# A graph layer with its skip bias as one more TensorE product per node row tile, and y summed in place of x

## The chip, the core and the metric

One NeuronCore of a Trainium2 chip runs the whole kernel. The metric is device time in microseconds (us). The engines are TensorE (PE, with its weight loads as PEld), VectorE (DVE), ScalarE (ACT), GpSimd (POOL) and SyncE (SP); each takes its own instructions strictly in program order and waits on semaphores that the others raise.

## The reference, cut to what matters

A pre-norm graph attention layer over 50000 nodes of 256 features and 12500 edges sorted by destination, 8 heads of 32:

```python
h = jnp.maximum(_layernorm(x, axis=-1), 0.0)
q, k, v = h @ Wq + bq, h @ Wk + bk, h @ Wv + bv      # split in 8 heads of 32
e = edge_attr @ We
k_j, v_j, q_i = k[src] + e, v[src] + e, q[dst]
alpha = jnp.sum(q_i * k_j, axis=-1) / jnp.sqrt(jnp.float32(C))
alpha = segment_softmax(alpha, dst)                   # maximum and sum over the edges of a destination
out = segment_sum(v_j * alpha[:, :, None], dst)
x = x + out + h @ Ws + bs
```

## The kernel before

**Tiles.** There are 98 node tiles of 512 rows (128 partitions of 4 rows, the last one smaller) and 98 edge tiles of 128 edges, and step `n` of every engine's loop works on node tile `n` and edge tile `n` together. For all nodes the kernel writes `x + h @ Ws + bs`; rows that are the destination of an edge are computed again in the edge half, with attention, and scattered over them later.

**Node half of a step.** SP loads `x_in` (ring of `AHEAD` = 3 buffers). DVE takes row statistics two steps ahead (`bn`), POOL turns the variances into `rstd` by a power, DVE forms `shift`, ACT writes `normed` (scale, shift, relu). PE transposes it a pair of row tiles at a time into `ps_hT`; ACT copies that out as `hT_high` rounded to fp32r and DVE takes the rest, `hT_low`. PE then multiplies: per row tile two chunks of `hT_high` by the high and the low part of `Ws` and two of `hT_low` by the high part, six products of 256 columns into `ps_y` (`node_products`, L1170 and L1175). The bias does not go through PE here: POOL adds `bs_all`, the bias copied to all partitions, to the whole tile of x (`x_and_bias`, L531) in one of two buffers `x_bs`. DVE adds `ps_y` to that (`y_add`, L903, two pairs a step) and SP stores it.

**Edge half.** POOL gathers the rows of source, destination and edge attributes of tile `n + 3` by three indirect DMAs (`gather`, L511), which the next use of a buffer must wait for: it waits until DVE has written `final` of the tile that used it last (`skip_and_x`, L918). Query, skip, key and value come from products of 512 columns with their biases as one more product of `ones2` and `bias2` (two rows, high and low part, the rest zero). Ten steps behind, DVE compares the destinations of a tile with each other (`segments`, L942, the mask `same`), weighs the values (`weighted`, L950), PE sums them by the mask (L1223) and DVE adds the sums to `final` (L957). One step later POOL scatters the tile to the output (`scatter`, L521). Every seventh step and the one after it DVE also runs maxima and sums of scores over seven edge tiles (L965 to L987).

**Order.** It is written by hand as one `step(n)` per engine. POOL's is: add of x and bias, three gathers, `rstd`, scatter. DVE's is mask, `eT_low`, `weighted`, edge statistics, `final` (L918), `hT_low` of the first pair, node statistics, `var_eps`, `qk`, values, `hT_low` of the second pair, [maxima or sums], first `y_add`, scores, `hT_edge_low`, `shift`, second `y_add`, `final` (L957). PE's is query and skip, transposes of the first pair, key and value, transposes of the second pair, products of the first pair, edge transposes, products of the second pair, segment sums, attribute transposes.

Of the kernel before, what the change touches and what calls it, by code (L numbers as in the profile page):

```python
# [30 lines left out]
def build(nc, x, src, dst, edge_attr, Wq, bq, Wk, bk, Wv, bv, We, Ws, bs, out):  # L31
# [30 lines left out]
    AHEAD = 3  # L62
    NEG = -3.0e38
# [10 lines left out]
    with ctx:  # L74
# [9 lines left out]
        def ring(name):  # L84
            return [sem(f"{name}{r}") for r in range(AHEAD)]
# [10 lines left out]
        bias2 = sb("bias2", [P, 3 * D], F32R)  # L96
        bs_all = sb("bs_all", [P, D])
# [36 lines left out]
        end_keys = sb("end_keys", [H, TILES, 2])  # L134
# [7 lines left out]
        x_in = [sb(f"x_in{r}", [P, JT, D]) for r in range(AHEAD)]  # L142
        x_bs = [sb(f"x_bs{u}", [P, JT, D]) for u in range(2)]
# [4 lines left out]
        x_edge = [sb(f"x_edge{r}", [P, 2, D]) for r in range(AHEAD)]  # L148
        e_in = [sb(f"e_in{r}", [P, D]) for r in range(AHEAD)]
# [22 lines left out]
        run_sum = sb("run_sum", [GH, P])  # L172
        seg_sum = sb("seg_sum", [GH, P])
        share = sb("share", [GH, P])
# [15 lines left out]
        def staged(slot):  # L190
            return x_bs[slot // JT][:, slot % JT, :]

        def bank(name):
# [20 lines left out]
        given_qs = x_bs[0][:, :, :].rearrange("p j d -> p (j d)").rearrange("p (c n) -> p c n", c=KC)  # L214
        given_kv = x_bs[1][:, :, :].rearrange("p j d -> p (j d)").rearrange("p (c n) -> p c n", c=KC)
# [9 lines left out]
        bias_low_k = weighted[0:1, :].bitcast(F32R)  # L225
        limit = final[:, TILES - 2, 0:TILES]
# [3 lines left out]
            .rearrange("p a d -> p (a d)").rearrange("p (g e) -> p g e", e=P)  # L230
        end_rows = [x_in[0][0:TILES, e, :] for e in range(2)]
# [18 lines left out]
        s_bias = sem("biases_loaded")  # L250
# [28 lines left out]
        s_x = ring("x_arrived")  # L279
        s_row = sem2("dst_row_arrived")  # L280
        s_gath = ring("gathered")
        s_store = sem2("y_stored")
        s_bn = sem("bn_ready")
        s_var = sem("var_eps_ready")
        s_rstd = sem("rstd_ready")
# [15 lines left out]
        s_xbs = sem("x_bs_ready")  # L301
# [76 lines left out]
        def _(sp):  # L378
            def load_x(n):
                r = n % AHEAD  # L380
                if n == FULL:
                    sp.dma_start(x_in[r][0:RP, 0:RJ, :], x_rest).then_inc(s_x[r], 16)
                else:
                    sp.dma_start(x_in[r][:, :, :], x_groups[n]).then_inc(s_x[r], 16)
# [5 lines left out]
            def store_y(n):  # L390
                u = n % 2
                if n == FULL:
                    sp.dma_start(out_rest, x_bs[u][0:RP, 0:RJ, :]).then_inc(s_store[u], 16)
                else:
                    sp.dma_start(out_groups[n], x_bs[u][:, :, :]).then_inc(s_store[u], 16)
# [70 lines left out]
            sp.wait_ge(s_normed[1], TILES)  # L466
            sp.wait_ge(s_xbs, TILES)
# [10 lines left out]
        def _(pool):  # L478
# [17 lines left out]
            pool.wait_ge(s_bias, 16)  # L496

            def rstd_of(n):
                pool.wait_ge(s_var, n + 1)
                wait(pool, s_normed[1], n + 1 - AHEAD)  # L500
# [3 lines left out]
            def gather(n):  # L504
                r = n % AHEAD
# [10 lines left out]
            def scatter(m, stored):  # L516

                for u in range(2):
                    wait(pool, s_store[u], 16 * ((stored + 1 - u) // 2))
# [6 lines left out]
            def x_and_bias(n):  # L526
                r, u = n % AHEAD, n % 2
                p, j = nodes(n == FULL)
                pool.wait_ge(s_x[r], 16 * (n // AHEAD + 1))
                wait(pool, s_store[u], 16 * (n // 2))  # L530
                pool.tensor_tensor(x_bs[u][0:p, 0:j, :], x_in[r][0:p, 0:j, :],  # L531
                                   bs_all[0:p, :].unsqueeze(1).to_broadcast([p, j, D]), ALU.add)\
                    .then_inc(s_xbs, 1)

            def step(n):
                x_and_bias(n)
# [29 lines left out]
            pool.wait_ge(s_w_low, 3)  # L566
# [28 lines left out]
        def _(act):  # L595
            act.dma_start(bs_all[:, :], bs.partition_broadcast(P)).then_inc(s_bias, 16)
# [9 lines left out]

            def turned_scores(b):
                act.wait_ge(s_alphaT, b + 1)
                wait(act, s_below, b)
# [9 lines left out]
            def shares(b):  # L619
                act.wait_ge(s_share_T, b + 1)  # L620
                wait(act, s_weighted, (b - 1) * GT)
                act.activation(att[b % 2][:, :], ps_att, ACT.Copy).then_inc(s_att, 1)
                act.wait_ge(s_seg_sum, b + 1)
                act.activation(ends_of[:, b, 2:4], seg_sum[:, 0:P:P - 1], ACT.Copy).then_inc(s_end_sum, 1)

            def normalise_edges(n):
                r = n % AHEAD
                act.wait_ge(s_shift, n + 1)
                wait(act, s_edgeT, n)
                for k in range(2):  # L630
                    done = act.activation(edge_normed[:, k, :], x_edge[r][:, k, :], ACT.Relu,  # L631
# [3 lines left out]
            def normalise_node(n, j):  # L635
                r = n % AHEAD
                p, rows = nodes(n == FULL)
                act.wait_ge(s_shift, n + 1)
                wait(act, s_nodeT[j // 2], n)
                done = act.activation(normed[0:p, j, :], x_in[r][0:p, j, :], ACT.Relu,  # L640
# [4 lines left out]
            def edge_hT(n):  # L645
                act.wait_ge(s_edgeT, n + 1)
                wait(act, s_src, n)
# [4 lines left out]
            def attr_T(n):  # L652
                act.wait_ge(s_eT, n + 1)
                wait(act, s_kv, n)
# [3 lines left out]
            def node_hT(n, pair):  # L658
                act.wait_ge(s_nodeT[pair], n + 1)
                wait(act, s_mm[pair], n)  # L660
# [43 lines left out]
            act.dma_start(bias2[1:2, 2 * D:3 * D].bitcast(F32), bias_low_k.bitcast(F32)).then_inc(s_bias2, 16)  # L704
            act.wait_ge(s_w_low, 3)
# [14 lines left out]
        def _(dve):  # L720
# [595 lines left out]
```

## Time and profile before

| what | value |
|---|---|
| three runs | 1197.53, 1198.39, 1198.4 us (median 1198.39) |
| profiled execution, its own time | 1198.83 us |
| its span, first to last instruction | 1197.0 us |
| instructions | 20058 |
| mean granted TensorE clock | 0.934 |
| busy: PE, PEld | 948.4, 830.7 us |
| busy: DVE, ACT, POOL | 1045.6, 552.3, 775.0 us |
| DMA | 161.39 MB, mean 135 GB/s |

Busy time is time with an instruction under way, a stalled one too. The time of an execution is its span and a little around it.

### The profile page before, as it was taken

How to read it: one execution, taken by the hardware profiler on the slowest of the kernel's cores; microseconds unless marked ns; L12 is line 12 of the kernel's file. 1: busy time of each engine (PE TensorE's matmuls, PEld its weight loads, DVE VectorE, ACT ScalarE, POOL GpSimd, SP SyncE). 2: the span in 40 equal slices, each digit the busy share in tenths (PEclk: the TensorE clock that was granted, in tenths of full speed). 3: DMA queues.
4: the chain of work that ended last, by engine and by line, in shares of the span. 5: the costliest groups of instructions: out<-in, count | busy, mean ns of one | idle time of the engine just before them, and what ended most of it. 6: DMA issues, size and time to landing. Idle time of an engine off the chain costs nothing.

```text
span 1197.0 us, 20058 instructions
## 1 busy us (share of the span) xinstructions
PE 948.4 (79%) x5916; PEld 830.7 (69%) x5916; DVE 1045.6 (87%) x1935; ACT 552.3 (46%) x1166; POOL 775.0 (65%) x606
## 2 busy tenths in 40 slices
PE   0588788888888878888888888887888878888862
PEld 0477677777777767777777777776777767777740
DVE  3698899999899999998998899998999989989952
ACT  1355555454544454545544444454455445454510
POOL 3566667667667667676676666766767666676621
PEclk9999899899999998999999999999899989999975
DMA  5244443443444444434444344444444434444322
GB/s 136 81 130 143 146 145 132 136 147 120 157 142 137 150 137 139 154 121 160 150 140 143 134 141 143 136 156 138 141 155 141 142 115 159 140 154 138 108 75 31
DMA packets 67129, 161.39 MB, mean 135 GB/s; under 512 B 13966, under 2 KB 29670, under 8 KB 67022
## 3 DMA queue, kind: packets, MB, share of 16 engines
q1 hardware_dynamic: 46502, 109.77, 27.2%
q0 software_dynamic: 18864, 48.88, 13.5%
q10 hardware_dynamic: 1656, 1.45, 0.4%
q8 instruction: 50, 0.82, 0.3%
q14 instruction: 57, 0.47, 0.1%
HBM read 98.17 MB, written 64.31 MB: 136 GB/s over the span
## 4 chain that ended last, share of the span: by engine, by line
issue 35%; DVE 30%; PE 18%; POOL 11%; DMA 1%; ACT 1%; DVEq 1%; SPq 1%; POOLq 0%; ACTq 0%
PE ps_y L1170 7%; POOL rstd L501 5%; DVE bn L873 4%; POOL e_in L511 4%; DVE hT_low L862 3%; PE ps_y L1175 3%; DVE weighted L950 3%; DVE final L957 3%; DVE final L918 3%; DVE eT_low L912 2%; PE ps_hT L1158 2%; PE ps_sums L1223 2%; DVE shift L892 2%; DVE bn L881 2%; PE ps_hT_edge L1130 2%
## 5 line engine op out<-in xcount | busy, mean ns | idle before, releaser
L511 POOL DMA_INDIRECT x_edge<-in_x,tile_rows x196 | 201.8, 1030 | 314.5 <-DVE final L918 255.1
L531 POOL TENSOR_TENSOR x_bs<-x_in,bs_all 128x1024 f32<-128x1024 f32 x98 | 234.4, 2392 | 3.6 <-DMA out_rows<-x_bs 0.9
L1170 PE MATMUL ps_y<-w_qs_high,hT_high 128*128 128x256 f32 (+1 forms) x782 | 236.5, 322 | 0.0
L640 ACT ACTIVATE normed<-x_in,shift,rstd 128x256 f32<-128x256 f32 x391 | 221.0, 590 | 0.0
L1170 PE MATMUL ps_y<-w_qs_low,hT_high 128*128 128x256 f32 (+1 forms) x782 | 217.6, 299 | 0.0
L1158 PE MATMUL ps_hT<-ident,normed 128*128 128x128 f32 (+1 forms) x782 | 124.3, 283 | 115.7 <-DVE hT_low L862 115.7
L942 DVE TENSOR_SCALAR same<-dst_row,dst_col 128x128 f32<-128x128 f32 x98 | 194.8, 1988 | 0.0
L1158 PEld LDWEIGHTS ps_hT<-ident,normed 128*128 128x128 f32 (+1 forms) x782 | 92.3, 143 | 145.5 <-issue 101.9
L663 ACT ACTIVATE hT_high<-ps_hT 128x512 fp32r<-128x512 f32 x196 | 115.5, 589 | 135.8 <-PE ps_hT L1158 135.6
L1175 PE MATMUL ps_y<-w_qs_high,hT_low 128*128 128x256 f32 (+1 forms) x782 | 166.9, 298 | 0.0
L1170 PEld LDWEIGHTS ps_y<-w_qs_low,hT_high 128*128 128x128 f32 (+1 forms) x782 | 164.3, 210 | 0.0
L1170 PEld LDWEIGHTS ps_y<-w_qs_high,hT_high 128*128 128x128 f32 (+1 forms) x782 | 164.2, 210 | 0.0
L631 ACT ACTIVATE edge_normed<-x_edge,shift,rstd 128x256 f32<-128x256 f32 x196 | 106.9, 593 | 107.2 <-DVE shift L892 106.3
L903 DVE TENSOR_TENSOR x_bs<-ps_y,x_bs 128x512 f32<-128x512 f32 x196 | 133.9, 683 | 14.7 <-PE ps_y L1175 13.6
L501 POOL TENSOR_TENSOR rstd<-var_eps,minus_half 128x6 f32<-128x6 f32 x98 | 134.9, 1376 | 8.5 <-DVE var_eps L885 6.1
L862 DVE TENSOR_TENSOR hT_low<-ps_hT,hT_high 128x512 fp32r<-128x512 f32 x196 | 132.9, 678 | 5.8 <-ACT hT_high L663 5.8
L1175 PEld LDWEIGHTS ps_y<-w_qs_high,hT_low 128*128 128x128 f32 (+1 forms) x782 | 132.1, 208 | 0.0
L521 POOL DMA_INDIRECT out_rows<-final,tile_rows x98 | 101.8, 1039 | 44.9 <-DVE final L957 19.6
L881 DVE BATCH_NORM_STATS2 bn<-x_in 128x6 f32<-128x512 f32 x196 | 127.2, 689 | 0.0
L892 DVE SCALAR_TENSOR_TENSOR shift<-bn,rstd 128x6 f32<-128x6 f32 x98 | 71.2, 727 | 56.1 <-POOL rstd L501 56.0
L511 POOL DMA_INDIRECT e_in<-in_edge_attr,tile_rows x98 | 97.9, 999 | 29.9 <-issue 29.9
L655 ACT ACTIVATE eT_high<-ps_e 128x256 fp32r<-128x256 f32 x98 | 37.9, 387 | 141.4 <-PE ps_e L1147 141.4
(150 smaller groups left out, 1966.4 us busy)
## 6 DMA issues: line engine op xcount, KB each, us to landing
x_in<-in_x SPq DMA_DIRECT2D x97, 512.0 KB, 4.4
out_rows<-x_bs SPq DMA_DIRECT2D x97, 512.0 KB, 3.0
dst_row<-dst_table SPq DMA_DIRECT2D x98, 64.0 KB, 3.5
x_edge<-in_x,tile_rows POOLq DMA_INDIRECT x196
e_in<-in_edge_attr,tile_rows POOLq DMA_INDIRECT x98
out_rows<-final,tile_rows POOLq DMA_INDIRECT x98, 3.6
final<-dst_table SPq DMA_DIRECT2D x7, 56.0 KB
x_in<-in_x SPq DMA_DIRECT2D x1, 336.0 KB, 3.9
```

Of the source, the lines that this page charges most:

```text
L501: pool.tensor_tensor(rstd[n % AHEAD][:, :], var_eps[:, :], minus_half[:, :], ALU.pow)\
L511: pool.indirect_dma_start(out=to, out_offset=None, in_=table[:, :], in_offset=bass.IndirectOffsetOnAxis(ap=tile_rows[:, n, k:k + 1], axis= ...
L531: pool.tensor_tensor(x_bs[u][0:p, 0:j, :], x_in[r][0:p, 0:j, :], bs_all[0:p, :].unsqueeze(1).to_broadcast([p, j, D]), ALU.add)\
L640: done = act.activation(normed[0:p, j, :], x_in[r][0:p, j, :], ACT.Relu, scale=rstd[r][0:p, 2 + j:3 + j], bias=shift[r][0:p, 2 + j:3 + j])
L663: act.activation(hT[pair][:, 0:count, :, 0:p], ps_hT[:, :].rearrange("a (t c p) -> a t c p", t=2, c=KC)[:, 0:count, :, 0:p], ACT.Copy).the ...
L862: dve.tensor_tensor(hT_low[pair][:, 0:count, :, 0:p], ps_hT[:, :].rearrange("a (t c p) -> a t c p", t=2, c=KC)[:, 0:count, :, 0:p], hT[pai ...
L881: dve.bn_stats(bn[n % 2][0:p, 2 + 2 * k:4 + 2 * k, :].rearrange("p r s -> p (r s)"), in_turn(x_in[r][0:p, 2 * k:2 * k + 2, :])).then_inc(s ...
L903: dve.tensor_tensor(x_bs[u][0:p, at, :], ps_y[pair][0:p, 0:count * D].rearrange("p (t d) -> p t d", d=D), x_bs[u][0:p, at, :], ALU.add).th ...
L942: dve.tensor_scalar(same[m % 2][:, :], dst_row[m % 2][:, :], dst_col[:, m + 1:m + 2], None, ALU.is_equal).then_inc(s_same, 1)
L1158: done = pe.transpose(ps_hT[:, at:at + p], normed[0:p, 2 * pair + k, chunk(c)], ident[0:p, 0:p])
L1170: pe.matmul(at, hT[pair][:, k, c, 0:p], w_qs[part][:, c, D:2 * D], start=c == 0 and part == 0, stop=False)
L1175: done = pe.matmul(at, hT_low[pair][:, k, c, 0:p], w_qs[0][:, c, D:2 * D], start=False, stop=c == KC - 1)
```

## The change

The bias of the node rows moves to PE: `node_products` gets a seventh product per row tile, `ones2` by the fourth quarter of `bias2`, which is now 1024 wide and holds `bs` as well (one more rounding, one more subtraction and one more small DMA ahead of the loop). `x_and_bias`, `bs_all` and `x_bs` are gone. `y_add` sums `ps_y` onto `x_in` itself, SP stores from there, and the ring of `x_in` has 5 buffers (`XR`). SP loads tile `n + 3` once the store of tile `n - 2` has landed, and counts the stores for POOL (`s_stored`). The rings of gathered edge rows have 4 buffers (`ER`), so a gather waits for `final` of one tile earlier. The mask takes two tensor operands, the column being broadcast, in place of one tensor and a scalar operand. Waits that other waits imply are left out on all engines; some small buffers share memory.

```diff
     AHEAD = 3
+    ER = AHEAD + 1
+
+    XR = AHEAD + 2
...
             def step(n):
                 if n >= BEHIND:
                     next_row(n - BEHIND)
+                if n >= STORED:
+                    sp.wait_ge(s_store[n % 2], 16 * (n // 2))
+                    sp.sem_inc(s_stored, 1)
                 if n + AHEAD < TILES:
-                    sp.wait_ge(s_normed[1], n + 1)
-                    sp.wait_ge(s_xbs, n + 1)
+                    if n < XR - AHEAD:
+                        sp.wait_ge(s_w_low, 3)
                     load_x(n + AHEAD)
...
             def gather(n):
-                r = n % AHEAD
-                wait(pool, s_part, n + 1 - AHEAD)
-                wait(pool, s_edge_normed, n + 1 - AHEAD)
-                wait(pool, s_eT, n + 1 - AHEAD)
+                r = n % ER
+                wait(pool, s_part, n + 1 - ER)
...
-            def x_and_bias(n):
-                r, u = n % AHEAD, n % 2
-                p, j = nodes(n == FULL)
-                pool.wait_ge(s_x[r], 16 * (n // AHEAD + 1))
-                wait(pool, s_store[u], 16 * (n // 2))
-                pool.tensor_tensor(x_bs[u][0:p, 0:j, :], x_in[r][0:p, 0:j, :],
...
             def y_add(n, pair):
...
-                dve.tensor_tensor(x_bs[u][0:p, at, :],
-                                  ps_y[pair][0:p, 0:count * D].rearrange("p (t d) -> p t d", d=D),
-                                  x_bs[u][0:p, at, :], ALU.add).then_inc(s_y[pair], 1)
+                rows = x_in[n % XR][0:p, 2 * pair:2 * pair + count, :]
+                dve.tensor_tensor(rows, ps_y[pair][0:p, 0:count * D].rearrange("p (t d) -> p t d", d=D),
+                                  rows, ALU.add).then_inc(s_y[pair], 1)
...
                 dve.wait_ge(s_row[m % 2], 16 * (m // 2 + 1))
-                wait(dve, s_sums, m - 1)
-                dve.tensor_scalar(same[m % 2][:, :], dst_row[m % 2][:, :], dst_col[:, m + 1:m + 2], None,
-                                  ALU.is_equal).then_inc(s_same, 1)
+                dve.tensor_tensor(same[m % 2][:, :], dst_row[m % 2][:, :],
+                                  dst_col[:, m + 1:m + 2].to_broadcast([P, P]), ALU.is_equal).then_inc(s_same, 1)
...
                     for c in range(KC):
-                        done = pe.matmul(at, hT_low[pair][:, k, c, 0:p], w_qs[0][:, c, D:2 * D],
-                                         start=False, stop=c == KC - 1)
+                        pe.matmul(at, hT_low[pair][:, k, c, 0:p], w_qs[0][:, c, D:2 * D],
+                                  start=False, stop=False)
+                    done = pe.matmul(at, ones2[:, 0:p], bias2[:, 3 * D:4 * D], start=False, stop=True)
                 done.then_inc(s_mm[pair], 1)
```

On POOL, one step of the loop's steady part before, from the add of one tile on (`x_edge` and `e_in` are the gathered rows):

```order
L531 TENSOR_TENSOR x_bs<-x_in,bs_all 128x1024 [waits y_stored1,x_arrived0]
L511 DMA x_edge<-in_x,tile_rows 128x256 [waits edge_attr_transposed,edge_normed_ready,final_part_ready]
L511 DMA x_edge<-in_x,tile_rows 128x256
L511 DMA e_in<-in_edge_attr,tile_rows 128x256
L501 TENSOR_TENSOR rstd<-var_eps,minus_half 128x6 [waits normed_pair_ready1,var_eps_ready]
L521 DMA out_rows<-final,tile_rows 50000x256 [waits final_ready,y_stored1,y_stored0]
```

The same place on POOL in the changed kernel:

```order
L510 DMA x_edge<-in_x,tile_rows 128x256 [waits final_part_ready]
L510 DMA x_edge<-in_x,tile_rows 128x256
L510 DMA e_in<-in_edge_attr,tile_rows 128x256
L502 TENSOR_TENSOR rstd<-var_eps,minus_half 128x6 [waits var_eps_ready]
L523 DMA out_rows<-final,tile_rows 50000x256 [waits final_ready,node_tiles_stored]
```

The add is gone, the order of the rest is the same, and the scatter waits for SP's count instead of the stores themselves.

On DVE, the turn from one step to the next before, from the statistics' `shift` to the weighing of values:

```order
L892 SCALAR_TENSOR_TENSOR shift1<-bn0,rstd1 128x6 [waits normed_pair_ready1,rstd_ready]
L903 TENSOR_TENSOR x_bs0<-ps_y1,x_bs0 128x512 [waits x_bs_ready,node_products_done1]
L957 TENSOR_TENSOR final<-final,ps_sums 128x256 [waits final_part_ready,sums_done]
L942 TENSOR_SCALAR same1<-dst_row1,dst_col 128x128 [waits sums_done,dst_row_arrived1]
L912 TENSOR_TENSOR eT_low<-ps_e,eT_high 128x256 [waits eT_high_ready]
L950 TENSOR_TENSOR weighted<-v_ring,att1 128x256 [waits sums_done,att_ready,v_ready]
```

The same place on DVE in the changed kernel:

```order
L871 SCALAR_TENSOR_TENSOR shift0<-bn0,rstd0 128x6 [waits rstd_ready]
L880 TENSOR_TENSOR x_in4<-ps_y1,x_in4 128x512 [waits node_products_done1]
L928 TENSOR_TENSOR final<-final,ps_sums 128x256 [waits sums_done]
L915 TENSOR_TENSOR same1<-dst_row1,dst_col 128x128 [waits dst_row_arrived1]
L888 TENSOR_TENSOR eT_low<-ps_e,eT_high 128x256 [waits eT_high_ready]
L922 TENSOR_TENSOR weighted<-v_ring,att1 128x256
```

Nothing changes its place on DVE: the mask still follows `shift`, which waits for POOL's `rstd`; the mask has another form, and the sums go to `x_in`.

On PE, the end of the first pair's products in the changed kernel, where the two rows with `bias2` are new:

```order
L1142 MATMUL ps_y0<-w_qs_high,hT_low0 128x256 x2
L1144 MATMUL ps_y0<-bias2,ones2 128x256
L1137 MATMUL ps_y0<-w_qs_high,hT_high0 128x256
L1137 MATMUL ps_y0<-w_qs_low,hT_high0 128x256
L1137 MATMUL ps_y0<-w_qs_high,hT_high0 128x256
L1137 MATMUL ps_y0<-w_qs_low,hT_high0 128x256
L1142 MATMUL ps_y0<-w_qs_high,hT_low0 128x256 x2
L1144 MATMUL ps_y0<-bias2,ones2 128x256
L1097 MATMUL ps_hT_edge<-ident,edge_normed 128x128 [waits edge_normed_ready]
```

The second pair gets two such rows as well, four a step and 391 in all; the rest of PE's order is as it was.

## Rows read from the trace of the kernel before

**Rows 1.** The page's chain that ended last: shares of the span.
```profile
issue 35%; DVE 30%; PE 18%; POOL 11%; DMA 1%; ACT 1%; DVEq 1%; SPq 1%; POOLq 0%; ACTq 0%
```

**Rows 2.** Chain that ended last, 628 to 642 us: start, duration, work.
```profile
629.01 0.41 DVE eT_low L912
...
630.37 0.33 DVE final L918
...
640.23 0.41 DVE eT_low L912
```

**Rows 3.** Timeline of POOL, same stretch: start, duration, instruction, idle before and releaser.
```profile
637.81 2.41 POOL L531 TENSOR_TENSOR x_bs<-x_in,bs_all 128x1024 f32<-128x1024 f32 x1
642.71 1.05 POOL L511 DMA_INDIRECT x_edge<-in_x,tile_rows  x1 [2.49 <-DVE final L918]
...
647.95 1.05 POOL L521 DMA_INDIRECT out_rows<-final,tile_rows  x1 [0.20 <-issue]
```

**Rows 4.** Timeline of DVE, same stretch.
```profile
636.56 0.17 DVE L892 SCALAR_TENSOR_TENSOR shift<-bn,rstd 128x6 f32<-128x6 f32 x1 [1.07 <-POOL rstd L501]
...
637.58 2.73 DVE L942 TENSOR_SCALAR same<-dst_row,dst_col 128x128 f32<-128x128 f32 x1
```

**Rows 5.** Line L942 over the whole run: nanoseconds, minimum/median/maximum.
```profile
L942 DVE TENSOR_SCALAR same<-dst_row,dst_col x98: 271/2557/2739, 151.5 to 1172.0; 128x128 f32<-128x128 f32 x98
```

**Rows 6.** Groups by line: count, busy us, mean ns, idle before.
```profile
L942 DVE TENSOR_SCALAR same<-dst_row,dst_col 128x128 f32<-128x128 f32 x98 | 194.8, 1988 | 0.0
...
L892 DVE SCALAR_TENSOR_TENSOR shift<-bn,rstd 128x6 f32<-128x6 f32 x98 | 71.2, 727 | 56.1 <-POOL rstd L501 56.0
```

**Rows 7.** Timeline of PE, the same stretch.
```profile
631.44 0.63 PE L1158 MATMUL ps_hT<-ident,normed 128*128 128x128 f32 x4 [0.93 <-DVE hT_low L862]
...
639.21 0.28 PE L1204 MATMUL ps_kv<-bias,ones 128*128 128x256 f32 x1
639.32 0.28 PE L1212 MATMUL ps_kv<-w_e_high,eT_high 128*128 128x256 f32 x1
...
639.67 0.28 PE L1212 MATMUL ps_kv<-w_e_low,eT_high 128*128 128x256 f32 x1
640.70 0.50 PE L1215 MATMUL ps_kv<-w_e_high,eT_low 128*128 128x256 f32 x2 [0.75 <-DVE eT_low L912]
```

**Rows 8.** Timeline, a step with maxima and one with sums over seven tiles.
```profile
599.17 0.41 DVE L965 TENSOR_TENSOR_SCAN run_max<-brk,alphaT 56x128 f32<-56x128 f32 x1
...
600.06 0.28 DVE L972 TENSOR_TENSOR expd<-alphaT,seg_max 56x128 f32<-56x128 f32 x1
...
610.38 0.41 DVE L979 TENSOR_TENSOR_SCAN run_sum<-keep,expd 56x128 f32<-56x128 f32 x1
...
611.66 1.36 POOL L501 TENSOR_TENSOR rstd<-var_eps,minus_half 128x6 f32<-128x6 f32 x1
...
612.25 0.28 DVE L987 TENSOR_TENSOR share<-expd,run_sum 56x128 f32<-56x128 f32 x1
```

**Rows 9.** Timeline of PE: the first product of step 0 and of step 97.
```profile
40.59 0.77 PE L1184 MATMUL ps_qs<-w_qs_high,hT_edge_high 128*128 128x512 f32 x1 [0.35 <-ACT hT_edge_high L648]
...
1139.84 0.48 PE L1184 MATMUL ps_qs<-w_qs_high,hT_edge_high 128*128 128x512 f32 x1
```

**Rows 10.** Who waited for whom: us in total, times, longest us.
```profile
PE ps_hT L1158 <- DVE hT_low L862: 115.7, 93, 1.5
```

**Rows 11.** Stretches: us; busy PE, PEld, DVE, ACT, POOL; granted clock, DMA share, GB/s.
```profile
589.40:620.10 30.70, 25.20 (x163) 21.46 (x162) 30.02 (x57) 15.66 (x36) 20.36 (x15) 1.00 0.41 133
620.10:623.60 3.50, 3.40 (x16) 3.43 (x17) 2.60 (x6) 1.57 (x3) 2.74 (x3) 0.51 0.69 210
...
145.00:1139.00 994.00, 835.45 (x5282) 740.29 (x5281) 914.93 (x1666) 489.69 (x1036) 680.19 (x518) 0.95 0.43 141
```

**Rows 12.** DMA issues: KB each, median us from issue to landing.
```profile
x_in<-in_x SPq DMA_DIRECT2D x97, 512.0 KB, 4.4
out_rows<-x_bs SPq DMA_DIRECT2D x97, 512.0 KB, 3.0
```

More of the change, by code:

```diff
@@ L82, in sem2, with ring @@
             return [sem(f"{name}{u}") for u in range(2)]
-        def ring(name):
-            return [sem(f"{name}{r}") for r in range(AHEAD)]
+        def ring(name, size=AHEAD):
+            return [sem(f"{name}{r}") for r in range(size)]
         w_e = [sb(f"w_e_{part}", [P, KC, D], F32R) for part in ("high", "low")]
@@ L140, in build @@
         scatter_rows = sb("scatter_rows", [P, TILES], I32)
-        x_in = [sb(f"x_in{r}", [P, JT, D]) for r in range(AHEAD)]
-        x_bs = [sb(f"x_bs{u}", [P, JT, D]) for u in range(2)]
+        x_in = [sb(f"x_in{r}", [P, JT, D]) for r in range(XR)]
         normed = sb("normed", [P, JT, D])
@@ L146, in build @@
         hT_low = [sb(f"hT_low{j}", [P, 2, KC, P], F32R) for j in range(2)]
-        x_edge = [sb(f"x_edge{r}", [P, 2, D]) for r in range(AHEAD)]
-        e_in = [sb(f"e_in{r}", [P, D]) for r in range(AHEAD)]
+        x_edge = [sb(f"x_edge{r}", [P, 2, D]) for r in range(ER)]
+        e_in = [sb(f"e_in{r}", [P, D]) for r in range(ER)]
         dst_row = [sb(f"dst_row{u}", [P, P]) for u in range(2)]
@@ L190, in staged @@
         def staged(slot):
-            return x_bs[slot // JT][:, slot % JT, :]
+            return x_in[AHEAD + slot // JT][:, slot % JT, :]
         def bank(name):
@@ L284, in build @@
         s_var = sem("var_eps_ready")
+        s_stored = sem("node_tiles_stored")
         s_rstd = sem("rstd_ready")
@@ L465, in _ @@
             by_head = ends_table.rearrange("(t h) c -> h t c", h=H)
-            sp.wait_ge(s_normed[1], TILES)
-            sp.wait_ge(s_xbs, TILES)
+            for u in range(2):
+                sp.wait_ge(s_store[u], 16 * (TILES // 2))
             with nc.allow_non_contiguous_dma(reason="maxima and sums of the tiles' ends by head, once"):
@@ L516, in scatter @@
             def scatter(m, stored):
-                for u in range(2):
-                    wait(pool, s_store[u], 16 * ((stored + 1 - u) // 2))
+                if stored < TILES:
+                    pool.wait_ge(s_stored, stored)
+                else:
+                    for u in range(2):
+                        pool.wait_ge(s_store[u], 16 * (TILES // 2))
                 pool.wait_ge(s_final, m + 1)
@@ L860, in low_of_node_hT @@
                 dve.wait_ge(s_hT[pair], n + 1)
-                wait(dve, s_mm[pair], n)
                 dve.tensor_tensor(hT_low[pair][:, 0:count, :, 0:p],
@@ L932, in scores @@
                 dve.wait_ge(s_qk, n + 1)
-                wait(dve, s_alphaT, n // GT - 1)
+                if n % GT == 0:
+                    wait(dve, s_alphaT, n // GT - 1)
                 at = n % GT * H
@@ L1152, in node_transposes @@
                 pe.wait_ge(s_normed[pair], n + 1)
-                wait(pe, s_hT[1 - pair], n + pair)
                 wait(pe, s_hT_low_nodes[1 - pair], n + pair)
@@ L1163, in node_products @@
                 p, tiles = nodes(n == FULL)
-                pe.wait_ge(s_hT[pair], n + 1)
-                wait(pe, s_y[pair], n)
+                if pair:
+                    pe.wait_ge(s_hT[pair], n + 1)
                 for k in range(min(2, tiles - 2 * pair)):
```

106 lines of the change are left out of this document (33 added, 73 removed).

## The prediction, made before the changed kernel had run

> **What bounds the kernel now.** Start with the shares of the chain that ended last: DVE 30%, PE 18%, POOL 11%, and 35% "issue", time in which nothing seems to be waited for [rows 1]. No engine owns the chain, so the next view is the chain itself in a stretch of ordinary steps, in order of time. There it comes back to the same instruction: `eT_low` starts at 629.01 and at 640.23, so a step takes 11.22 us [rows 2], close to the mean over the whole loop, (1139.84 - 40.59) / 97 = 11.33 us [rows 9].
>
> The POOL timeline of the same stretch tells what makes up the 11.22. From the first gather (642.71) to the end of the scatter (647.95 + 1.05 = 649.00) POOL works 6.29 us. The add of x and bias takes 2.41 more. Then POOL stands 2.49 us and is released by `final`, L918 of DVE [rows 3]. 6.29 + 2.41 + 2.49 = 11.19: the step is a loop through POOL, though POOL is far from always busy.
>
> Why does L918 come so late? The DVE timeline shows it: the mask starts at 637.58 and lasts 2.73 us, to 640.31, while POOL's add runs from 637.81 to 640.22 [rows 3, 4]. Over the run the mask takes 0.27 us at best and 2.56 us in the median [rows 5], so this is no calculation but a stall that ends with POOL's add. `shift`, whose ordinary length is 0.17 us [rows 4], has a mean of 0.73 [rows 6]: in the steps where it meets the add, it is the one held. So POOL's add is followed by DVE's `eT_low` to L918 (629.01 to 630.37 and its own 0.3), and only then can POOL gather: the two engines take turns. That is the "issue" of the chain.
>
> The busy shares hide this, because a held instruction counts as busy. PE shows the consequence: it waits for `hT_low` of DVE 93 times, 115.7 us in all [rows 10].
>
> **The add and the mask.** Removed: 98 adds on POOL. What the adds cost DVE is worked out from the groups: 98 x (1.99 - 0.28) = 168 us in the mask and 98 x (0.73 - 0.17) = 55 us in `shift` [rows 4 to 6], together 223 us or 2.3 us a step.
>
> The new form of the mask is not in the trace. Below, it costs the 0.27 us of the old form at its best; the nearest row is a subtraction of two tensors of 128 elements at 0.28 us [rows 5, 8]; above, it could be held by another POOL instruction (a rival below). I take 0.28.
>
> The Trainium skill (SBUF — State Buffer, section "SBUF: two separate sides") has a rule that speaks against this: a DVE instruction with two SBUF inputs also shares its read port with GpSimd, and whichever comes second is blocked for the whole of the other's instruction if that one reads SBUF. The held `shift`, which has two such inputs, agrees. But `share`, with two inputs of the same kind, starts at 612.25 inside the `rstd` that POOL runs from 611.66 to 613.02, and takes 0.28 us all the same [rows 8]. By the rule it would have waited until 613.02.
>
> DVE after: from `eT_low` at 629.01 to the mask at 637.58 an ordinary step takes 8.57 us, of which 1.07 are idle for `rstd` [rows 2, 4]; with an unheld mask 8.57 - 1.07 + 0.28 = 7.78 us. Of every seven steps one has maxima (599.17 to 600.34, 1.17 us) and one sums (610.38 to 612.53, 2.15 us) [rows 8], 3.32 / 7 = 0.47 a step: 8.25 us on average.
>
> POOL after: 6.29 us a step. Its loop with DVE is cut twice, as the add is gone and the gather waits for `final` of one tile earlier. The longer ring by itself I price at nothing: with 6.29 us of work POOL has 2.7 us to spare in a step of 9, and that slack covers the old wait too; without it the wait of 2.49 would return.
>
> **The product on PE.** PE's stream can be read unstalled here: from the transposes at 631.44 to the last high product of the attributes at 639.67 nothing waits, 8.23 us; that product and the two low ones add 3 x 0.11. That is 8.56 us a step. The price of the new product is read from one of the same form, `bias` by `ones` with 256 columns: its successor starts 0.11 us later (639.21 to 639.32) although its row says 0.28 [rows 7]. So four cost 0.44 us a step, on PE's own path, and PE needs **9.00 us**. Bounds: 0 if PE still waits at each turn, and 4 x 0.28 = 1.1 if nothing overlapped; the spacing of the same product decides for 0.44.
>
> PE at 9.00 is then longer than DVE at 8.25 and POOL at 6.29: the bound moves to PE.
>
> **Small edits.** `y_add` keeps its size, only its operand moves. The longer `bias2` adds two small DVE instructions and a DMA ahead of the loop; I count 1 us, as if nothing hid it, by rows of 0.3 to 0.4 us for such instructions [rows 8]. Implied waits left out: DVE's own sequencer holds 1% of the chain [rows 1], 12 us at the most; as queued instructions cover it, I take 0. SP's new wait for a store stands ahead of the next load and store on its queue: a store lands 3.0 us after its issue [rows 12] and is asked for a step later, so nothing is behind. POOL's scatter now waits for SP's count, with the next gathers behind it, inside POOL's 2.7 us of slack.
>
> **The sum.** PE's 9.00 holds where DVE keeps up. In the two steps of seven with extra work DVE needs 8.95 and 9.93 us, and PE waits for it. Between nothing (the slack of the others absorbs it) and 0.47 a step (all of it shows) I take half, 0.24: a step of 9.24 us.
>
> - Before the first product of step 0: 40.6 us [rows 9], and 1 us.
> - 97 steps of 9.24: 896 us.
> - From the first product of step 97 to the end: 1197.0 - 1139.84 = 57.2 us, of which the change touches nothing that is long.
>
> Together 995 us of span, 997 with the 1.8 us between span (1197.0) and execution (1198.83); the median of the runs shown is 0.4 below the profiled execution: **996 us**. Its own range is 965 (no extra, and some of the sequencer's time) to 1030 (all 0.47, and 0.1 a step of hand-offs).
>
> **Rivals.**
>
> *The slow clock stays.* From 145 to 1139 us the granted clock is 0.95, so a tenth of that time, 99 us, runs at 1.2 and not 2.4 GHz; one such stretch is 620.10 to 623.60, after 30.7 us in which PE was busy for 25.2 [rows 11]. Each stretches PE's work to at most double, so it costs up to 50 us. My sum has none, since it reads PE at the full clock and expects the waits that precede these stretches to go. If they came as often per microsecond, 5% of 896 us is 45 us: about 1041. For it: a busy PE still waits in two steps of seven. Against: PE would be streaming 97% of the time.
>
> *PE goes on waiting for DVE.* PE waits 115.7 us for `hT_low` [rows 10], 1.2 us a step. If the order on DVE, not the stall, makes `hT_low` late, most stays: 0.9 a step beyond what I counted would give 87 us more, 1083; half of it 1040. For it: L862 sits behind five instructions that wait for others. Against: DVE loses 2.3 us ahead of it in most steps.
>
> *The mask is still held.* By `rstd`, 1.36 us [rows 8], in each step: DVE then needs 8.25 + 1.36 = 9.61 us and becomes the bound, (9.61 - 9.24) x 97 = 36 us more, 1032. This is what the port rule above would give. Against it stand `share`, and the order: the mask follows `shift`, which waits for `rstd` to end.
>
> *Slower than before.* A buffer of `x_in` now lives from its load to the landing of y: load 4.4 us, about 2.6 steps from statistics to sum, store 3.0 us, and SP's issues of about 0.4 each [rows 12], within a ring of 5 steps. So 2.4 steps must hold 8.2 us, and the ring binds only below 3.4 us a step. To bring the step above 11.33, the two landings would have to grow from 7.4 to about 26 us. DMA engines are busy 43% now [rows 11] and move the same bytes in 0.82 of the time, so about 53%: far from it.
>
> **Chances.** My sum 0.63, slow clock 0.13, PE waiting 0.13, mask held 0.05, below 965 us (the extra work all absorbed and the waits' time gained too) 0.03, slower 0.02, and 0.01 for no change, within 0.2%, which is about what a measurement of this kernel can tell apart. Faster by more than that: 0.97. For 8 in 10 the range goes from 960 to 1075; it leaves out the upper half of PE's waiting, the slow case and little below.
>
> **What would show it.** The mask at 0.28 us with minimum and median alike, `shift` at 0.17; POOL near 6.3 us a step, mostly waiting for `var_eps` now, no longer for L918; L1144, the new product, 391 times at a spacing of 0.11; steps of 9.0 us with a longer pair in every seven; PE's waits for `hT_low` a fraction of 115.7; granted clock near 1 in the loop. I am wrong if PE still idles a microsecond or more in ordinary steps, if the mask's median stays above a microsecond, or if the low clock comes back every 30 us.

## The result, and the profile after

| | before | after |
|---|---|---|
| median of the runs | 1198.39 us (1197.53 to 1199.99, 4 runs) | 987.19 us (986.64 to 987.35, 4 runs) |
| span of the profiled execution | 1197.0 us | 985.5 us |

The ratio is 0.8236, with a 95% interval of 0.8221 to 0.8250. The forecast was 996 us, 0.9% above the measured time and inside its range. Two of the terms of its sum were off in opposite directions.

The page after, busy time by engine and the chain that ended last, answers to [rows 1]:

```profile
PE 913.7 (93%) x6307; PEld 828.7 (84%) x6307; DVE 838.1 (85%) x1936; ACT 552.0 (56%) x1166; POOL 542.7 (55%) x508
...
PE 92%; DVE 2%; DMA 2%; issue 1%; POOL 1%; ACT 1%; SPq 0%; DVEq 0%; POOLq 0%; ACTq 0%
```

The chain that belonged to nobody (35% "issue", 30% DVE, 18% PE) now belongs to PE with 92%. DVE is as busy as ever by its share, 85%, and hardly on the chain.

The groups of the mask and of `shift` (count, busy us and mean ns, idle before) answer to [rows 6]; then each line over the whole run, ns minimum/median/maximum, as in [rows 5]:

```profile
L915 DVE TENSOR_TENSOR same<-dst_row,dst_col 128x128 f32<-128x128 f32 x98 | 28.3, 289 | 0.0
L871 DVE SCALAR_TENSOR_TENSOR shift<-bn,rstd 128x6 f32<-128x6 f32 x98 | 15.9, 162 | 5.8 <-POOL rstd L502 5.8
```

```profile
L915 DVE TENSOR_TENSOR same<-dst_row,dst_col x98: 276/284/343, 129.7 to 960.1; 128x128 f32<-128x128 f32 x98
L871 DVE SCALAR_TENSOR_TENSOR shift<-bn,rstd x98: 146/156/232, 35.8 to 917.7; 128x6 f32<-128x6 f32 x98
```

No mask is held any more, and no `shift`: together 44.2 us instead of 266.0, so DVE got back 221.8 us where 223 were counted.

PE's timeline (start, duration), first from the transposes of one step to the same transposes of the next, with the new product between, then the first product of steps 0 and 97, which answers to [rows 9]:

```profile
601.47 0.60 PE L1125 MATMUL ps_hT<-ident,normed 128*128 128x128 f32 x4
...
602.63 0.28 PE L1144 MATMUL ps_y<-bias,ones 128*128 128x256 f32 x1
602.75 0.28 PE L1137 MATMUL ps_y<-w_qs_high,hT_high 128*128 128x256 f32 x1
...
610.58 0.49 PE L1125 MATMUL ps_hT<-ident,normed 128*128 128x128 f32 x3
```

```profile
39.11 0.76 PE L1152 MATMUL ps_qs<-w_qs_high,hT_edge_high 128*128 128x512 f32 x1 [0.35 <-ACT hT_edge_high L634]
...
927.64 0.48 PE L1152 MATMUL ps_qs<-w_qs_high,hT_edge_high 128*128 128x512 f32 x1
```

An ordinary step takes 610.58 - 601.47 = 9.11 us, and no row in it shows PE idle. Over the 97 steps the mean is (927.64 - 39.11) / 97 = 9.16 us. The product's successor starts 0.12 us after it.

POOL, one step, which answers to [rows 3], and what it waited for in all (us, times, longest):

```profile
602.31 1.36 POOL L502 TENSOR_TENSOR rstd<-var_eps,minus_half 128x6 f32<-128x6 f32 x1 [2.53 <-DVE var_eps L865]
...
607.88 1.00 POOL L510 DMA_INDIRECT e_in<-in_edge_attr,tile_rows  x1 [0.30 <-issue]
611.43 1.36 POOL L502 TENSOR_TENSOR rstd<-var_eps,minus_half 128x6 f32<-128x6 f32 x1 [2.55 <-DVE var_eps L865]
```

```profile
POOL rstd L502 <- DVE var_eps L865: 261.6, 97, 6.5
```

POOL works from 602.31 to 608.88 and then stands for 2.55 us. It still waits over a quarter of each step, but now because it is early: DVE waits for its `rstd` 5.8 us in the whole run. PE's waits for `hT_low` (115.7 us in [rows 10]) have left the list. The window 100 to 940 us (busy time of PE, PEld, DVE, ACT, POOL; granted clock, DMA share, GB/s) shows the clock at the upper level, 2.4 GHz, throughout, against 0.95 in [rows 11]:

```profile
100.00:940.00 840.00, 835.33 (x5851) 764.75 (x5849) 757.90 (x1737) 506.73 (x1078) 482.58 (x441) 1.00 0.54 172
```

### The profile page after: what moved, and what is told of

The parts are those of the page before. It is cut to its first block, busy times and chain, and to the rows that moved or that the text cites. A ratio compares the mean times of both kernels' runs of the same rounds, so it can differ in the third digit from the quotient of the medians.

```text
span 985.5 us, 17562 instructions
## 1 busy us (share of the span) xinstructions
PE 913.7 (93%) x6307; PEld 828.7 (84%) x6307; DVE 838.1 (85%) x1936; ACT 552.0 (56%) x1166; POOL 542.7 (55%) x508
## 4 chain that ended last, share of the span: by engine, by line
PE 92%; DVE 2%; DMA 2%; issue 1%; POOL 1%; ACT 1%; SPq 0%; DVEq 0%; POOLq 0%; ACTq 0%
PE ps_y L1137 19%; PE ps_y L1142 9%; PE ps_qs L1152 9%; PE ps_kv L1152 9%; PE ps_hT L1125 9%; PE ps_sums L1184 5%; PE ps_qs L1157 5%; PE ps_y L1144 5%; PE ps_kv L1175 5%; PE ps_kv L1157 5%; PE ps_hT_edge L1097 4%; PE ps_kv L1178 2%; PE ps_qs L1162 2%; PE ps_e L1115 2%; PE ps_kv L1167 1%
## 5 line engine op out<-in xcount | busy, mean ns | idle before, releaser
L1137 PE MATMUL ps_y<-w_qs_high,hT_high 128*128 128x256 f32 (+1 forms) x782 | 218.5, 302 | 0.0
L1137 PE MATMUL ps_y<-w_qs_low,hT_high 128*128 128x256 f32 (+1 forms) x782 | 202.3, 281 | 0.0
L880 DVE TENSOR_TENSOR x_in<-ps_y,x_in 128x512 f32<-128x512 f32 x196 | 134.4, 686 | 34.1 <-PE ps_y L1144 33.4
L1142 PE MATMUL ps_y<-w_qs_high,hT_low 128*128 128x256 f32 (+1 forms) x782 | 155.9, 281 | 0.0
L1137 PEld LDWEIGHTS ps_y<-w_qs_high,hT_high 128*128 128x128 f32 (+1 forms) x782 | 147.8, 189 | 0.0
L1137 PEld LDWEIGHTS ps_y<-w_qs_low,hT_high 128*128 128x128 f32 (+1 forms) x782 | 147.7, 189 | 0.0
L1142 PEld LDWEIGHTS ps_y<-w_qs_high,hT_low 128*128 128x128 f32 (+1 forms) x782 | 119.7, 188 | 0.0
L1144 PE MATMUL ps_y<-bias,ones 128*128 128x256 f32 x391 | 109.6, 280 | 0.0
L653 ACT ACTIVATE k_sb<-ps_kv 128x256 f32<-128x256 f32 x98 | 37.6, 384 | 109.4 <-PE ps_kv L1178 109.4
L1152 PE MATMUL ps_qs<-w_qs_high,hT_edge_high 128*128 128x512 f32 x196 | 86.1, 439 | 0.4 <-ACT hT_edge_high L634 0.4
```

Of the source, the lines that this page charges most:

```text
L880: dve.tensor_tensor(rows, ps_y[pair][0:p, 0:count * D].rearrange("p (t d) -> p t d", d=D), rows, ALU.add).then_inc(s_y[pair], 1)
L1137: pe.matmul(at, hT[pair][:, k, c, 0:p], w_qs[part][:, c, D:2 * D], start=c == 0 and part == 0, stop=False)
L1142: pe.matmul(at, hT_low[pair][:, k, c, 0:p], w_qs[0][:, c, D:2 * D], start=False, stop=False)
L1144: done = pe.matmul(at, ones2[:, 0:p], bias2[:, 3 * D:4 * D], start=False, stop=True)
L1152: pe.matmul(to, high[:, c, :], w[part][:, c, :], start=c == 0 and part == 0, stop=False)
```

## The experiments

Times are medians, with the ratio to the kernel before (median 1198.1 to 1198.5 us beside each group of runs) and its 95% interval. The theory: POOL's add holds DVE instructions that take two operands from SBUF, and that stall together with the gather's wait made the 11.2 us loop; once the add is gone, PE's stream is the bound. The rivals: the gain belongs to the new mask, to the longer ring, or to the waits left out.

**The mask alone.**

```diff
-                dve.tensor_scalar(same[m % 2][:, :], dst_row[m % 2][:, :], dst_col[:, m + 1:m + 2], None,
-                                  ALU.is_equal).then_inc(s_same, 1)
+                dve.tensor_tensor(same[m % 2][:, :], dst_row[m % 2][:, :],
+                                  dst_col[:, m + 1:m + 2].to_broadcast([P, P]), ALU.is_equal).then_inc(s_same, 1)
```

> The kernel before with the mask in its new form alone; the add on POOL stays. Theory: what holds the mask is the add on POOL and not the form of the mask, since `shift`, with two inputs from SBUF, was held as well. Then the new mask still has a median of about 2.5 us, POOL still waits about 2.5 us for `final` in each step, and the time is 1190 to 1205 us. Rival: only the old form with a scalar operand is held; the new one takes 0.28 us, DVE gains 1.7 us a step, `final` comes earlier, and with POOL's 6.29 + 2.41 = 8.70 us of work a step the time is 970 to 1080 us.

Measured: 1202.19 us, ratio 1.0044 (1.0029 to 1.0058). The new form, and then POOL's wait:

```profile
L942 DVE TENSOR_TENSOR same<-dst_row,dst_col x98: 275/2552/2805, 147.8 to 1172.2; 128x128 f32<-128x128 f32 x98
```

```profile
POOL x_edge L511 <- DVE final L918: 255.3, 93, 4.4
```

With two inputs the mask is held as with one and a scalar: median 2.55 us, [rows 5] had 2.56. The mask's form explains nothing of the gain.

**The longer gather ring alone.**

```diff
-            return [sem(f"{name}{r}") for r in range(AHEAD)]
+            return [sem(f"{name}{r}") for r in range(size)]
...
-                r = n % AHEAD
-                wait(pool, s_part, n + 1 - AHEAD)
+                r = n % ER
+                wait(pool, s_part, n + 1 - ER)
```

> The kernel before with a gather ring of four in place of three alone (three small buffers share memory with others to make room); add and mask are the old ones. Theory of the prediction: the loop through POOL is cut, as the gather waits for the tile before, but DVE still loses 2.3 us a step to the add: 8.25 + 2.3 = 10.55 us a step at least, 40.6 + 97 x 10.6 to 10.9 + 57.2 = 1125 to 1155 us. Rival 1: the wait of the gather was the whole limit and the held mask only filled idle time: 8.7 to 9.2 us a step, 945 to 990 us. Rival 2: the ring is worth nothing while the add stays: 1190 to 1200 us.

Measured: 1114.16 us, ratio 0.9310 (0.9291 to 0.9329), 11 us below the expected range. First `shift` and the mask over the run, then both engines in one step (POOL's timeline, then DVE's):

```profile
L892 DVE SCALAR_TENSOR_TENSOR shift<-bn,rstd x98: 143/2188/3133, 37.1 to 1043.5; 128x6 f32<-128x6 f32 x98
L942 DVE TENSOR_SCALAR same<-dst_row,dst_col x98: 271/348/382, 141.1 to 1085.3; 128x128 f32<-128x128 f32 x98
```

```profile
432.06 2.40 POOL L531 TENSOR_TENSOR x_bs<-x_in,bs_all 128x1024 f32<-128x1024 f32 x1
```

```profile
432.57 0.41 DVE L935 TENSOR_REDUCE alpha<-qk 128x8 f32<-128x256 f32 x1
433.03 0.69 DVE L853 TENSOR_TENSOR hT_edge_low<-ps_hT_edge,hT_edge_high 128x512 fp32r<-128x512 f32 x1
433.64 0.85 DVE L892 SCALAR_TENSOR_TENSOR shift<-bn,rstd 128x6 f32<-128x6 f32 x1
```

The gather no longer waits for `final`, and 84 us are gained. But the add only moved: it now meets `shift`, and that 0.15 us instruction lasts until the add ends (433.64 + 0.85 = 434.49 here, the add at 434.46; 2.2 us in the median step). The two DVE instructions ahead of it start and end inside the same add unhindered: `alpha` has one input, `hT_edge_low` takes one of its two from PSUM. The mask runs almost free (0.348 us in the median) without any change to it. So the add holds whichever instruction with two operands from SBUF it meets; once it also held `keep<-brk`, which reads one tensor from SBUF, for 2.35 us where 0.20 is usual.

POOL and DVE still take turns, by another way: POOL's `rstd` waits for DVE's `var_eps`, scatter and add follow, and DVE gets on when the add lets `shift` go.

```profile
POOL rstd L501 <- DVE var_eps L885: 157.5, 97, 4.9
```

The range was too high because it took 2.3 us a step for the hold. Here `shift` and the mask are busy for 146.6 + 31.6 us, where 98 x (0.17 + 0.28) would be 44.1: 134 us are lost in these two, 1.4 a step.

**Ring and mask, the add kept.** The two edits above together.

> The kernel before with both the longer gather ring and the new form of the mask, the add on POOL kept: about the change without its bias part. Theory: the same as with the ring alone within 1%, as the new mask is held as the old one was: 1125 to 1155 us. Rival: the new mask escapes the add, only `shift` is held (0.56 us a step): DVE needs about 8.8 us, POOL 8.7, PE 8.56, so about 9.0 us a step and 960 to 1000 us; the bias on TensorE would then not have been needed.

Measured: 1114.96 us, ratio 0.9320 (0.9299 to 0.9341), the same as with the ring alone. `shift` is held as there, 2.19 us in the median. So the longer ring and the new mask, without the bias part, are worth 83 us; the waits left out were not tried beside the add.

**The bias part alone.** The kernel after with the old mask, gather rings of three and the waits put back, for instance

```diff
-    ER = AHEAD + 1
+    ER = AHEAD
...
+                wait(pool, s_edge_normed, n + 1 - ER)
+                wait(pool, s_eT, n + 1 - ER)
```

> The change with only its bias part: the bias added by TensorE and y summed in place of x, with the old mask, gather rings of three and all the implied waits put back. Theory: the whole gain comes from the add that is gone, 985 to 1000 us; the old mask takes 0.27 us. Rival 1: the old mask is then held by `rstd` or by POOL's gathers, 1.0 to 1.4 us a step, 1010 to 1050 us. Rival 2: without the longer ring POOL waits for `final` again and the step is about 10 us, 1060 to 1080 us.

Measured: 987.38 us (987.16 to 988.52), ratio 0.8248 (0.8234 to 0.8262); the whole change has 0.8236 (0.8221 to 0.8250). POOL's waits and the old mask:

```profile
POOL x_edge L513 <- DVE final L910: 265.4, 90, 4.4
```

```profile
L935 DVE TENSOR_SCALAR same<-dst_row,dst_col x98: 270/281/379, 128.7 to 960.3; 128x128 f32<-128x128 f32 x98
```

The whole gain is there. POOL waits for `final` as long as before, 265.4 us against 255.1, and it costs nothing: the wait was the symptom of the loop, and with 2.41 us less work in it the loop is, as an estimate, 11.22 - 2.41 = 8.81 us long, shorter than PE's step. The longer ring and the waits left out are worth nothing that could be measured here, although the ring was worth 84 us as long as the add stood.

**A POOL instruction that reads nothing.** Ring and mask as above, with fills in place of the add.

```diff
-                pool.tensor_tensor(x_bs[u][0:p, 0:j, :], x_in[r][0:p, 0:j, :],
-                                   bs_all[0:p, :].unsqueeze(1).to_broadcast([p, j, D]), ALU.add)\
-                    .then_inc(s_xbs, 1)
+                for k in range(2):
+                    pool.memset(x_bs[u][0:p, 0:j, :], 0.0).then_inc(s_filled, 1)
+                    pool.wait_ge(s_filled, 2 * n + k + 1)
+                pool.memset(x_bs[u][0:p, 0:2, :], 0.0).then_inc(s_xbs, 1)
```

> The kernel before with the longer gather ring and the new mask, POOL's add replaced by three fills of the same buffer, about 2.5 us in all, which write it and read nothing (the node rows then lack x and the bias). Theory, by the rule on the read port (a DVE instruction that reads all its operands from SBUF waits for a POOL instruction that reads SBUF): the fills hold nothing, `shift` is at 0.15 to 0.25 us throughout, and the bound moves to TensorE at about 8.6 us a step, 940 to 985 us. Rival 1: any POOL instruction of a microsecond holds `shift`: mean 0.4 to 0.8 us, 1010 to 1060 us. Rival 2: the time with the add came from the order of POOL's work and not from the hold: within 1% of the 1115 us with the add.

Measured: 985.21 us, ratio 0.8221 (0.8204 to 0.8238). `shift` over the run; then POOL's timeline and DVE's in one step:

```profile
L894 DVE SCALAR_TENSOR_TENSOR shift<-bn,rstd x98: 142/166/177, 36.1 to 916.7; 128x6 f32<-128x6 f32 x98
```

```profile
602.16 1.37 POOL L502 TENSOR_TENSOR rstd<-var_eps,minus_half 128x6 f32<-128x6 f32 x1
...
604.78 1.99 POOL L533 MEMSET x_bs<- 128x1024 f32 x2
...
611.32 1.37 POOL L502 TENSOR_TENSOR rstd<-var_eps,minus_half 128x6 f32<-128x6 f32 x1
```

```profile
604.58 0.29 DVE L944 TENSOR_TENSOR same<-dst_row,dst_col 128x128 f32<-128x128 f32 x1
...
605.11 0.42 DVE L952 TENSOR_TENSOR weighted<-v_ring,att 128x256 f32<-128x256 f32 x1
```

`weighted`, with both inputs from SBUF, starts and ends inside the fills at its usual 0.42 us, and `shift` stays under 0.18, though here it ends before the fills begin. The mask starts inside POOL's scatter (603.73 to 604.78) and takes 0.29 us. Before, it began inside a scatter as well, 0.23 us ahead of the add's row [rows 3, 4], so the scatter is not what held it there. A busy POOL is then not enough to hold these instructions. The fills differ from the add in that they read nothing, but also in that they calculate nothing and are three instructions; which of these counts, and which of the add's two inputs, these runs don't separate. And there is one exception, in which a fill held an instruction that reads one tensor from SBUF (POOL's row, then DVE's):

```profile
107.08 1.95 POOL L533 MEMSET x_bs<- 128x1024 f32 x2
```

```profile
107.32 0.78 DVE L969 TENSOR_SCALAR keep<-brk 56x129 f32<-56x129 f32 x1
```

`keep` takes 0.20 us in the median; the only time that it starts inside a fill, it lasts to about the end of the first of the two, and the instruction behind it ends late with it. So two operands from SBUF against a POOL instruction that reads is not the only pair that collides.

The bound I named was wrong, though: the step is 611.32 - 602.16 = 9.16 us because POOL, with fills of 2.5 us, is busy or issuing all the time, and the chain is POOL's:

```profile
POOL 51%; issue 27%; PE 12%; DVE 4%; DMA 2%; POOLq 1%; ACT 1%; SPq 1%; DVEq 0%; ACTq 0%
```

The time matches that of the change by accident.

**The price of the product.** Left out, made twice, and made once with 512 columns:

```diff
-                    done = pe.matmul(at, ones2[:, 0:p], bias2[:, 3 * D:4 * D], start=False, stop=True)
```

> The kernel after without the product of bias and ones (the node rows then lack the bias bs). Theory: TensorE's stream is the bound and the product lies on it at its spacing of 0.117 us: 987 - 391 x 0.117 = 941 us; as DVE needs 8.95 and 9.93 us in two steps of seven, up to 0.2 us a step of waiting may return, so 940 to 962 us. Rival: the product fits into a wait of TensorE and the bound is elsewhere: 984 to 988 us.

```diff
+                    pe.matmul(at, ones2[:, 0:p], bias2[:, 3 * D:4 * D], start=False, stop=False)
```

> The kernel after with each product of bias and ones made twice (the node rows then hold the bias bs twice). Theory: every product adds its spacing, 987 + 391 x 0.117 = 1033 us, 1030 to 1038. Rival 1: 782 products of such a kind bring the slow clock back, which would give 1045 to 1085 us. Rival 2: there is slack on TensorE, and less than half of the 46 us shows: below 1010 us.

```diff
+                pe.matmul(ps_y[pair][0:p, 0:both * D].rearrange("p (t d) -> p t d", d=D), ones2[:, 0:p],
+                          bias2[:, 3 * D:4 * D].unsqueeze(1).to_broadcast([P, both, D]), start=True, stop=False)
```

> The kernel after with one product of bias and ones of 512 columns ahead of each pair of node row tiles, in place of two of 256 columns: 196 products in place of 391. Theory: the price goes by columns, since the 512-column product of the query's bias stands at a spacing of 0.24 us, twice the 0.12 of one with 256: 985 to 989 us, no change. Rival: half of the price is paid per instruction: 196 x 0.06 = 12 us less, 973 to 977 us.

Measured: 949.76 us without (ratio 0.7927, 0.7910 to 0.7943), 1031.51 us with two (0.8611, 0.8594 to 0.8628), 987.09 us with one of 512 columns (0.8236, 0.8225 to 0.8248). Two cost 44.3 us more than one, 391 x 0.113 us: PE's stream is the bound, without slack. Leaving it out gives only 37.4 us, because PE then catches up with DVE: of the 6.9 us that are missing, 6.0 are waits for `hT_edge_low`, 14 of them:

```profile
PE ps_qs L1156 <- DVE hT_edge_low L835: 6.0, 14, 0.8
```

The 512-column form changes nothing: the price goes by columns.

**Toward a faster version.** First the product for the key's bias is dropped, as the softmax doesn't need it:

```diff
-                pe.matmul(ps_kv[:, 0:D], ones2[:, :], bias2[:, 2 * D:3 * D], start=False, stop=False)\
-                    .then_inc(s_src, 1)
```

> The kernel after without the product that adds the key's bias bk, and without taking bk from the skip's bias: q times bk is the same for all edges of one node, so it falls out of the softmax, and the shares of a node add to 1, so the result is the reference's. Theory: with TensorE as the bound one product of 256 columns a step less is worth its spacing, 98 x 0.117 = 11.5 us: 974 to 978 us, faster than both kernels. Rival: the product stood in front of a wait for `eT`, which then takes its place: 985 to 988 us.

Measured: 976.80 us, ratio 0.8155 (0.8139 to 0.8171): 10.4 us below the kernel after, 98 x 0.106 us, and the fastest kernel that computes the whole reference, with the two that follow. These move small matmuls together:

```diff
                     edge_transposes(n + 1)
+                    attr_transposes(n + 1)
                 node_products(n, 1)
                 if n >= BEHIND:
                     segment_sums(n - BEHIND)
-                if n + 1 < TILES:
-                    attr_transposes(n + 1)
```

> The kernel without the key's bias (976.8 us), and with the transposes of the edge attributes moved up to stand right behind those of the edge rows. Theory: in the trace after, the second matmul behind each group of transposes comes 0.20 us (256 columns) or 0.32 us (512) after the first, where the spacing is 0.12 or 0.23 elsewhere; so each change from transposes to products costs about 0.09 us on TensorE's path. One change a step less gives 98 x 0.09 = 8.8 us: 966 to 970 us. Rival: the 0.09 us is something else (the first product's weights), or the transposes then wait for the gathered attributes: 975 to 980 us or more.

Measured: 976.26 us, ratio 0.8143 (0.8132 to 0.8154). Then with the sums moved as well:

```diff
                     edge_transposes(n + 1)
+                if n >= BEHIND:
+                    segment_sums(n - BEHIND)
+                if n + 1 < TILES:
+                    attr_transposes(n + 1)
                 node_products(n, 1)
```

> The kernel without the key's bias (976.8 us), with both the matmul of the segment sums and the transposes of the edge attributes moved up to stand right behind the transposes of the edge rows. The run that moved the transposes alone left the number of changes between the kinds of matmul at five a step, since the sums stand between products as two passes of their own. Theory: the 0.09 us is paid at each change from such matmuls (transposes or sums) to the products; four changes a step in place of five give 98 x 0.09 = 8.8 us: 966 to 970 us. Rival: the cost hangs on something else, and moving gives nothing: 975 to 978 us.

Measured: 976.45 us, ratio 0.8147 (0.8135 to 0.8158). My theory missed twice. PE's timeline of the last one:

```profile
606.45 0.60 PE L1094 MATMUL ps_hT_edge<-ident,edge_normed 128*128 128x128 f32 x4
606.89 0.60 PE L1179 MATMUL ps_sums<-weighted,same 128*128 128x256 f32 x2
607.32 0.38 PE L1112 MATMUL ps_e<-ident,e_in 128*128 128x128 f32 x2
607.46 0.36 PE L1134 MATMUL ps_y<-w_qs_high,hT_high 128*128 128x256 f32 x1
607.66 0.28 PE L1134 MATMUL ps_y<-w_qs_low,hT_high 128*128 128x256 f32 x1
...
609.19 0.40 PE L1149 MATMUL ps_qs<-w_qs_high,hT_edge_high 128*128 128x512 f32 x1
609.43 0.39 PE L1149 MATMUL ps_qs<-w_qs_low,hT_edge_high 128*128 128x512 f32 x1
```

The first product of `ps_qs` lost its gap, 0.24 us to the next in place of 0.32. But the sums now come 0.44 us after the edge transposes, where a product came after 0.36. From the edge transposes to the second product behind the group are 1.21 us here, and with the 0.24 that makes 1.45. In the trace after, the same rows stand in two places:

```profile
603.57 0.60 PE L1097 MATMUL ps_hT_edge<-ident,edge_normed 128*128 128x128 f32 x4
603.93 0.37 PE L1137 MATMUL ps_y<-w_qs_high,hT_high 128*128 128x256 f32 x1
604.13 0.28 PE L1137 MATMUL ps_y<-w_qs_low,hT_high 128*128 128x256 f32 x1
...
605.67 0.59 PE L1184 MATMUL ps_sums<-weighted,same 128*128 128x256 f32 x2
606.10 0.38 PE L1115 MATMUL ps_e<-ident,e_in 128*128 128x128 f32 x2
606.24 0.48 PE L1152 MATMUL ps_qs<-w_qs_high,hT_edge_high 128*128 128x512 f32 x1
606.56 0.40 PE L1152 MATMUL ps_qs<-w_qs_low,hT_edge_high 128*128 128x512 f32 x1
```

They take 604.13 - 603.57 = 0.56 and 606.56 - 605.67 = 0.89 us, again 1.45. The gap moved and did not go; what it belongs to stays open.

## Why the prediction was right, and where it missed

- **What bounds the kernel before: right.** The add holds the mask or `shift`, and the step is a loop through POOL. With the gather's wait loosened and the add kept, the kernel has 1114 us; with the add gone and the old wait kept, 987.
- **The mask's price of 0.28 us: right**, by 0.289 in the mean. The reason is the absent add, not the new form: beside the add, the new form takes 2.55 us. The sum needed no more than that, since the add goes in the same change.
- **PE's stream: 9.00 us said, 9.11 measured**, 97 x 0.11 = 10.7 us. The product is 4 x 0.117 = 0.47 instead of 0.44. The rest is the 8.56 us that I read off a step of before, with three products taken at 0.11 us; with the product at its true price the rest of the stream is 9.11 - 0.47 = 8.64.
- **Half of the groups' extra work: 0.24 us a step said, next to nothing found.** This is the step that missed most. The mean step is 9.16 - 9.11 = 0.05 us above the ordinary one, so 97 x 0.19 = 18.4 us were too much. By the sum's own terms DVE's 8.95 us lie below PE's 9.00, and only 9.93 - 9.00 = 0.93 us in seven steps, 0.13 a step, could have made PE wait. PE hardly waits even then. Two steps in seven are longer, by about 0.1 and 0.4 us, and each has one more transpose on PE, which the sum left out. In the longer one it is that of the shares:

```profile
316.46 0.40 PE L1178 MATMUL ps_kv<-w_e_high,eT_low 128*128 128x256 f32 x2
316.79 0.27 PE L1192 MATMUL ps_e<-ident,alphaT 56*128 56x56 f32 x1
...
317.39 0.36 PE L1137 MATMUL ps_y<-w_qs_high,hT_high 128*128 128x256 f32 x1
```

  That stretch takes 317.39 - 316.46 = 0.93 us, and 0.59 in the step before it, which has no such transpose; a late `hT_edge_low` adds 0.06. DVE is busy 757.90 of 840 us in the window after, so 0.9 us a step are spare even with the groups' work counted. Only where PE's step is shorter does DVE's extra work show: without the product PE waits the 6.0 us above.
- **Head and tail.** The first product of step 0 comes at 39.11, 2.5 us before the 41.6 that I counted. It comes at 38.75 with the bias part alone and at 40.36 with the longer ring alone, so the bias part brings it; by which of its edits stays open. The tail is 985.5 - 927.64 = 57.9 us for 57.2. Sum of the deviations: -2.5 + 10.7 - 18.4 + 0.7 = -9.5 us, which is 995 against 985.5. The two largest, 10.7 and -18.4, partly cancel, so that the total came within 0.9% is in part luck.
- **Edits priced at nothing: right.** The longer ring, the waits left out and the mask together change nothing between 987.38 and 987.19 us.
- **The rivals.** The slow clock did not stay: 1.00 from 100 to 940 us, and with 391 more products the time grew by no more than their spacing. PE does not wait for `hT_low`. The ring of `x_in` never bound, although a load now lands after 6.2 us; no wait for one is on any engine's list:

```profile
x_in<-in_x SPq DMA_DIRECT2D x97, 512.0 KB, 6.2
```

- **The rule on the read port.** The runs bear it out where POOL's instruction reads 128x1024 elements: in the run with the longer ring `shift` is held for 2.19 us in the median, and the fills held neither `weighted` nor the mask. The Trainium skill (SBUF — State Buffer, section "SBUF: two separate sides") words it like that, for a DVE instruction with two SBUF inputs against a GpSimd one that reads SBUF; the traces agree, 2.19 against 0.166 us. The runs do not bear it out for `rstd`, which reads 128x6: in the trace after, an instruction with two inputs from SBUF starts inside it and takes its usual 0.41 us, where a hold until 566.83 would have added 0.28. Why `rstd` holds nothing stays open.

```profile
565.47 1.36 POOL L502 TENSOR_TENSOR rstd<-var_eps,minus_half 128x6 f32<-128x6 f32 x1 [2.49 <-DVE var_eps L865]
566.55 0.41 DVE L947 TENSOR_TENSOR_SCAN run_max<-keep,expd 56x128 f32<-56x128 f32 x1
```

  The rival that the rule gave, the mask held by `rstd`, did not come, with 0.343 us for the longest mask after; but the mask follows `shift`, which waits for `rstd` to end, so it could hardly have come.

## What to carry to other kernels

When a short instruction has a median nearly ten times its minimum, look at what runs on the other engine at that moment: here a 2.4 us POOL instruction that reads SBUF cost DVE most of its length wherever it met an instruction with two SBUF operands, and a shift in time only changed which one was held, while rewriting the mask changed nothing. A wait that goes round a loop stops costing anything when enough work leaves the loop, so loosening the wait and removing the work are not two gains. Once an engine streams without a gap, price every instruction on it by its spacing, and extra work elsewhere by the slack of the steps around it, not by half of it.

## What the runs showed of the hardware that was not expected

- A load of `x_in` of 512 KB takes 6.2 us to land where it took 4.4 [rows 12], with the DMA share at 0.54 and 172 GB/s in place of 0.43 and 141 [rows 11]; no engine waited for it in the loop, with the ring of five.
- The hold takes whatever comes, by busy time: 194.8 us on the mask and 71.2 on `shift` before [rows 6], 31.6 and 146.6 with the longer ring.
- Joining transposes, sums and transposes of another tile into one group on PE saves nothing: 1.45 us in both orders.
